# z of three tiles turned in 32x32 blocks by VectorE and regrouped by DMA through DRAM, in place of TensorE transposes

## The diff under test

In even chunks 2, 4 and 6 TensorE's transposes of z are left out. VectorE transposes z in 32x32 blocks (z_turn), SyncE stores the result to DRAM and, in the odd chunk after it, loads it so that each group of 32 partitions gets its own features; ScalarE reads it from there, and VectorE's products with u stand in that odd chunk, behind the statistics of the next tile. The loads of q and u and the store of y move by a chunk or within one. The fourth tile keeps TensorE's transposes.

```diff
--- before.py
+++ after.py
@@ -58,6 +58,7 @@
             return nc.dram_tensor(name, shape, F32).ap()
 
         q_dram = scratch("q_dram", (NT, P, NK, TILE))
+        turn_dram = scratch("turn_dram", (2 * NT, P // DH, P, TILE))
         u_dram = scratch("u_dram", (NT, P, NK, TILE))
         y_dram = scratch("y_dram", (NT, P, NK, TILE))
         g_dram = scratch("g_dram", (2, P, NK, TILE))
@@ -189,6 +190,9 @@
         g_done = sem("g_done")
         o_ready = sem("o_ready")
         zt_ready = sem("zt_ready")
+        z_turned = sem("z_turned")
+        z_turn_stored = sem("z_turn_stored")
+        z_turn_loaded = sem("z_turn_loaded")
         zg_done = sem("zg_done")
         y_done = sem("y_done")
         y_hi = sem("y_hi")
@@ -507,6 +511,22 @@
                 for j in range(2):
                     sp.dma_start(u_dram[2 * p + j][:, 2 * g_:2 * g_ + 2, :], (hb, g)[g_][:, j::2, :])\
                       .then_inc(u_stored[g_], 16)
+
+            def turn_store(n, region, stored):
+                sp.dma_start(turn_dram[n].rearrange("g p x -> p g x"), region).then_inc(stored, 16)
+
+            def turn_load(n, region, loaded):
+                for g_ in range(P // DH):
+                    own = slice(g_ * DH, (g_ + 1) * DH)
+                    sp.dma_start(region[own, :, :], turn_dram[n][g_].rearrange("(g p) x -> p g x", p=DH)).then_inc(loaded, 16)
+
...
             def store_rows(i):
 
@@ -586,6 +606,11 @@
                         load_wd(0)
                     elif c < NCP - 1:
                         next_weights(gate(1, c + 1))
+                    if p == 1 and c % 2 == 1 and c >= 3:
+
+                        sp.wait_ge(z_turn_stored, 16 * (c // 2))
+                        turn_load(NT + c // 2 - 1, half_of(rb, 0), z_turn_loaded)
+                        sp.dma_start(half_of(ra, 0), q_dram[c // 2]).then_inc(q_loaded, 16)
                     if p == 1 and c >= 1:
                         load_wd_second(c - 1)
                         load_wd(c)
@@ -598,6 +623,21 @@
                         load_x_spread(3)
                         for j in range(2):
                             sp.dma_start(half_of(ra, j), xT[:, :, (2 + j) * TILE:(3 + j) * TILE]).then_inc(xt_ready[j], 16)
+                    if p == 1 and c == 4:
+                        sp.wait_ge(w_split, splits(v_ring(1), 5))
+                        sp.dma_start(raw[:, :, :], w_o).then_inc(wo_loaded, 16)
+                    if p == 1 and c == 1:
+                        sp.dma_start(half_of(ra, 1), u_dram[0]).then_inc(u_loaded, 16)
+                    if p == 1 and c in (4, 6):
+
+                        sp.wait_ge(y_stored, 16 * (c // 2 - 1))
+                        sp.dma_start(half_of(ra, 1), u_dram[c // 2 - 1]).then_inc(u_loaded, 16)
+                    if p == 1 and c == 4:
+                        sp.dma_start(raw_down[:, :, :], y_dram[0][:, 0:2, :]).then_inc(y_loaded[0], 16)
+                        sp.dma_start(wsum[:, :, :].rearrange("p a n -> p (a n)"),
+                                     y_dram[0][:, 2:4, :].rearrange("p a n -> p (a n)")).then_inc(y_loaded[0], 16)
+                    if p == 1 and c < NCP - 1:
+                        load_ops(up(p, c + 1))
                     if p == 1 and c == 0:
 
                         sp.wait_ge(kv_added, 1 + NT)
@@ -605,30 +645,15 @@
                             sp.wait_ge(q_stored[j], 32)
                             sp.wait_ge(u_stored[j], 64)
                         sp.dma_start(half_of(ra, 0), q_dram[0]).then_inc(q_loaded, 16)
-                    s = c // 2
                     if p == 1 and c % 2 == 0 and 2 <= c <= 6:
-
-                        sp.wait_ge(o_ready, NB * s)
-                        sp.dma_start(half_of(ra, 0), q_dram[s]).then_inc(q_loaded, 16)
-                    if p == 1 and c == 4:
-                        sp.wait_ge(w_split, splits(v_ring(1), 5))
-                        sp.dma_start(raw[:, :, :], w_o).then_inc(wo_loaded, 16)
-                    if p == 1 and c == 1:
-                        sp.dma_start(half_of(ra, 1), u_dram[0]).then_inc(u_loaded, 16)
+                        sp.wait_ge(z_turned, NB * (c // 2))
+                        turn_store(NT + c // 2 - 1, half_of(ra, 0), z_turn_stored)
                     if p == 1 and c % 2 == 1 and c >= 3:
 
-                        sp.wait_ge(y_stored, 16 * s)
-                        sp.dma_start(half_of(ra, 1), u_dram[s]).then_inc(u_loaded, 16)
-                    if p == 1 and c == 3:
-                        sp.dma_start(raw_down[:, :, :], y_dram[0][:, 0:2, :]).then_inc(y_loaded[0], 16)
-                        sp.dma_start(wsum[:, :, :].rearrange("p a n -> p (a n)"),
-                                     y_dram[0][:, 2:4, :].rearrange("p a n -> p (a n)")).then_inc(y_loaded[0], 16)
-                    if p == 1 and c < NCP - 1:
-                        load_ops(up(p, c + 1))
-                    if p == 1 and c % 2 == 0 and 2 <= c <= 6:
-
-                        sp.wait_ge(y_done, NK * s)
-                        sp.dma_start(y_dram[s - 1], half_of(ra, 1)).then_inc(y_stored, 16)
+                        sp.wait_ge(y_done, NK * (c // 2))
+                        sp.dma_start(y_dram[c // 2 - 1], half_of(ra, 1)).then_inc(y_stored, 16)
+            sp.wait_ge(y_stored, 16 * (NT - 1))
+            sp.dma_start(half_of(ra, 1), u_dram[NT - 1]).then_inc(u_loaded, 16)
 
             sp.wait_ge(h_done, 3 * 2 * NCP)
             sp.wait_ge(c11_done, LAST + 1)
@@ -647,7 +672,7 @@
 
             for m in range(NK):
                 store_out(0, m, out_done_pool, m + 1)
-            sp.wait_ge(zt_ready, NK * NT)
+            sp.wait_ge(zt_ready, NK)
             sp.dma_start(gate_of(1), g_dram[1]).then_inc(g_loaded[1], 16)
             sp.wait_ge(y_done, NK * NT)
             sp.dma_start(residual(1), xT[:, :, TILE:2 * TILE]).then_inc(xt_loaded[1], 16)
@@ -1078,9 +1103,16 @@
             def zgs(s):
                 if s >= 1:
                     act.wait_ge(y_done, NK * s)
+                if s < NT - 1:
+                    act.wait_ge(z_turn_loaded, 16 * (P // DH) * (s + 1))
                 for m in range(NK):
-                    act.wait_ge(zt_ready, NK * s + m + 1)
-                    act.activation(half_of(rb, 1)[:, m, :], bank[4 + m][:, :], ACT.Identity,
+                    if s < NT - 1:
+                        source = half_of(rb, 0)[:, :, m * P:(m + 1) * P].rearrange("p g (b n) -> p g b n", b=NB)
+                        out = half_of(rb, 1)[:, m, :].rearrange("p (b g n) -> p g b n", b=NB, n=DH)
+                    else:
+                        act.wait_ge(zt_ready, m + 1)
+                        source, out = bank[4 + m][:, :], half_of(rb, 1)[:, m, :]
+                    act.activation(out, source, ACT.Identity,
                                    bias=cols[:, LNB, m:m + 1], scale=cols[:, LNG, m:m + 1]).then_inc(zg_done, 1)
 
             def wo_his(ks):
@@ -1152,7 +1184,7 @@
                         wv_his(1, range(0, 4))
                     down_his(C)
                     snapshot(up(p, c))
-                    if p == 1 and c % 2 == 0:
+                    if p == 1 and c % 2 == 1 and c >= 3:
                         zgs(c // 2 - 1)
                     if p == 1 and c == NCP - 1:
                         y_his(0)
@@ -1512,11 +1544,17 @@
 
             def z_blocks(s, blocks):
                 if s >= 1:
-                    dve.wait_ge(zt_ready, NK * s)
+                    dve.wait_ge(zg_done, NK * s)
                 else:
                     for j in range(2):
                         dve.wait_ge(q_stored[j], 32)
                 z_apply(NT + s, o_block, half_of(rb, 0), blocks)
+
+            def z_turn(s):
+                dve.wait_ge(z_normal, NB * (s + 1))
+                for b in range(NB):
+                    dve.transpose(half_of(ra, 0).rearrange("p g (m b n) -> p g m b n", m=NK, b=NB)[:, :, :, b, :],
+                                  half_of(rb, 0)[:, b, :].rearrange("p (m g n) -> p g m n", m=NK, n=DH)).then_inc(z_turned, 1)
 
             def y_products(s):
                 dve.wait_ge(u_loaded, 16 * (s + 1))
@@ -1599,6 +1637,8 @@
                     if p == 1 and c % 2 == 1:
                         ln_scale_of(NT + c // 2, o_block, lambda b: dve.wait_ge(o_ready, NB * (c // 2) + b + 1))
                     if p == 1 and c % 2 == 0:
+                        z_turn(c // 2 - 1)
+                    elif p == 1 and c >= 3:
                         y_products(c // 2 - 1)
                     if p == 0:
                         u_sums(up(p, c), (lambda: x_op_los(1)) if C == NCP - 1 else None)
@@ -1823,8 +1863,6 @@
                         if c % 2 == 1:
 
                             pe.wait_ge(z_normal, NB * ((c - 1) // 2 + 1))
-                        elif c >= 2:
-                            pe.wait_ge(zg_done, NK * (c // 2 - 1) + b + 1)
                     elif g_ == 1 and n < 4:
                         pe.wait_ge(f_added, sums(C, (5, 6, 7, 4)[n]))
                     elif n >= 4:
```

(10 more changed lines are left out.)

## The program it belongs to

```python
xn = layernorm(x)                                # x: 1 x 2048 x 512
q = k = elu(heads(xn @ Wqk + bqk))               # 16 heads of 32
v = silu(xn @ Wv + bv)
u = silu(xn @ Wu + bu)
kv = einsum('bhnd,bhne->bhde', k, heads(v))      # summed over all 2048 tokens
out = einsum('bhnd,bhde->bhne', q, kv)           # back to 2048 x 512
out = u * (layernorm_without_affine(out) * ln_g + ln_b)
s = out @ Wo + bo
g = silu((silu(xn @ w_gate.T) * (xn @ w_up.T)) @ w_down.T)
return x + s * g
```

## Where the time went without the edit

| | before |
|---|---|
| median of 3 runs (lowest to highest) | 693.19 us (691.89 to 693.71) |
| profiled execution, its own time | 692.08 us |
| its span | 690.3 us |
| TensorE busy (PE) | 680.4 us, 99% |
| VectorE busy (DVE) | 489.8 us, 71% |
| ScalarE busy (ACT) | 277.6 us, 40% |
| GpSimd busy (POOL) | 333.5 us, 48% |
| granted TensorE clock, mean | 1.00 |
| bytes moved by DMA | 163.25 MB, mean 236 GB/s, best of 40 slices 397 GB/s |
| chain that ended last | PE 89%, DVE 8%, issue 2%, DMA 1%, ACT 1% |

### One profiled run, no edit

How to read it: one execution, slowest core, us unless ns; L and a number is a source line. 1 busy time by engine, 2 the same in 40 slices (tenths; PEclk the granted TensorE clock), 3 DMA queues, 4 the chain that set the end, 5 groups by cost and what they waited for, 6 DMA issues and landing times.

```text
span 690.3 us, 10369 instructions
## 1 busy us (share of the span) xinstructions
PE 680.4 (99%) x3624; PEld 563.6 (82%) x3624; DVE 489.8 (71%) x751; ACT 277.6 (40%) x477; POOL 333.5 (48%) x310
## 2 busy tenths in 40 slices
PE   8999999999999999999999999999999999999997
PEld 7778788888887788888888878888888888888886
DVE  6795365667579568778554366878797788969884
ACT  4578744345243434345455422225042313341340
POOL 4568679696778959782000004224050404134542
PEclk9999999999999999999999999999999999999999
DMA  6159987997848667460688865649595965724683
GB/s 233 57 208 349 355 290 259 310 397 268 306 134 295 233 227 270 176 221 33 214 305 290 295 231 161 232 149 359 155 318 174 373 213 177 259 78 147 250 315 143
DMA packets 99027, 163.25 MB, mean 236 GB/s; under 512 B 9888, under 2 KB 47008, under 8 KB 96160
## 3 DMA queue, kind: packets, MB, share of 16 engines
q1 hardware_dynamic: 98976, 162.58, 67.7%
HBM read 94.12 MB, written 68.43 MB: 235 GB/s over the span
## 4 chain that ended last, share of the span: by engine, by line
PE 89%; DVE 8%; issue 2%; DMA 1%; ACT 1%; SPq 0%; POOL 0%; DVEq 0%; ACTq 0%; POOLq 0%
PE bank L1637 28%; PE bank L1639 28%; PE bank L1638 28%; PE bank L1841 2%; PE bank L1850 1%; PE bank L1771 1%; PE bank L1760 1%; DMA raw<-in_w_v 1%; DVE stats L1176 1%; DVE f L1508 1%; DVE hb L1351 1%; DVE hb L1410 1%; DVE xt_lo L1276 1%; DVE ra L1228 0%; DVE xt_lo L1531 0%
## 5 line engine op out<-in xcount | busy, mean ns | idle before, releaser
L1637 PE MATMUL bank<-xt_hi,wop_hi 128*128 128x512 f32 x352 | 138.0, 392 | 1.3 <-DVE u L1334 1.1
L1639 PE MATMUL bank<-xt_hi,wop_lo 128*128 128x512 f32 x352 | 137.0, 389 | 0.0
L1638 PE MATMUL bank<-xt_lo,wop_hi 128*128 128x512 f32 x352 | 137.0, 389 | 0.0
L1637 PE MATMUL bank<-xb_hi,wop_hi 128*128 128x512 f32 x272 | 106.6, 392 | 0.0
L1639 PE MATMUL bank<-xb_hi,wop_lo 128*128 128x512 f32 x272 | 105.9, 389 | 0.0
L1638 PE MATMUL bank<-xb_lo,wop_hi 128*128 128x512 f32 x272 | 105.9, 389 | 0.0
L741 POOL TENSOR_TENSOR hb<-hb 128x512 f32<-128x512 f32 x7 | 11.3, 1615 | 179.5 <-DVE hb L1433 179.5
L1063 ACT ACTIVATE h_hi<-hb 128x512 fp32r<-128x512 f32 x57 | 34.3, 631 | 126.1 <-DVE hb L1410 125.2
L1637 PEld LDWEIGHTS bank<-xt_hi,wop_hi 128*128 128x128 f32 x352 | 66.1, 188 | 16.3 <-DVE u L1334 2.3
L1637 PE MATMUL bank<-h_hi,wd 128*128 128x512 f32 x200 | 78.2, 391 | 0.1
L1638 PE MATMUL bank<-h_lo,wd 128*128 128x512 f32 x200 | 77.8, 389 | 0.0
(11 more groups left out here) (158 smaller groups left out, 1265.6 us busy)
## 6 DMA issues: line engine op xcount, KB each, us to landing
ops_dram<-wop_hi SPq DMA_DIRECT2D x60, 256.0 KB, 4.5
ops_dram<-wop_lo SPq DMA_DIRECT2D x60, 256.0 KB, 4.5
wop_hi<-ops_dram SPq DMA_DIRECT2D x60, 256.0 KB, 3.4
wop_lo<-ops_dram SPq DMA_DIRECT2D x60, 256.0 KB, 4.4
raw<-in_w_in SPq DMA_DIRECT2D x20, 512.0 KB, 4.1
wd<-seven_dram SPq DMA_DIRECT2D x7, 896.0 KB, 6.1
raw_down<-in_w_down SPq DMA_DIRECT2D x8, 512.0 KB, 5.5
q_dram<-rb SPq DMA_DIRECT2D x4, 1024.0 KB, 6.6
```

What stands on the lines that cost most here:

```text
L1637: pe.matmul(out, w[0], a[0], start=first, stop=False, skip_group_check=onto)
L1638: pe.matmul(out, w[0], a[1], start=False, stop=False, skip_group_check=onto)
L1639: return pe.matmul(out, w[1], a[0], start=False, stop=last, skip_group_check=onto)
```

## Measured

Slower: a run takes 4.6% more time than it did.

| | before | after |
|---|---|---|
| median | 692.54 us (691.38 to 693.71, 4 runs) | 724.97 us (721.65 to 726.89, 4 runs) |
| ratio to before | | 1.0463, 95% interval 1.0416 to 1.0511 |
| span of the profiled execution | 690.3 us | 724.5 us |
| TensorE busy (PE) | 680.4 us | 685.0 us |
| VectorE busy (DVE) | 489.8 us | 496.4 us |

A forecast was written before the change was run, and what follows sets the result against it. TensorE, busy 680.4 of 690.3 us at full clock, was taken to bound the kernel. From 693.2 us: minus 5.0 (transposes), plus 2.1 (products with u), plus 4.6 (late weights) gave 694.9 us, between 688.5 and 701.

The forecast's parts named there:

- TensorE bounds the kernel, and its 48 transposes are worth 5.0 us: TensorE, busy 680.4 of 690.3 us, loses 16 transposes of z in each of three even chunks: 1.66 us a tile, 5.0 us saved.
- A block transpose costs VectorE what any 128x512 pass costs, so the even chunks lose next to nothing: Even chunks: four block transposes, about 0.66 us each, replace VectorE's products with u (2.63 us), losing next to nothing.
- The products with u cost 0.7 us in each odd chunk, 2.1 us in all: Three odd chunks: VectorE's moved products with u delay the sum the seventh product needs, about 0.7 us each, 2.1 us lost.
- The weights come late behind 2 MB; 2 us in chunks 3 and 5, 0.6 us in chunk 7: SyncE's queue: turned z and q ahead of the second-half down weights cost 2 us in chunks 3 and 5, 0.6 in 7.
- The way to the other side: SyncE's queue: small weight transfers are served beside large ones, so only VectorE's loss stays: 690.3 us; faster was given 0.34.

## Review

### Why the prediction was wrong

The forecast was slower, 694.9 us, between 688.5 and 701; the kernel took 724.97 us, 32 us (4.6%) more than before. The main cause is that the down weights for the second half of a chunk land late, because 2 MB (turned z and q) are issued ahead of them in the same queue. Put alone into the kernel before, with no other work changed, these loads cost 17.2 us (710.50 against 693.32 us); with the weights issued ahead of them, and so also ahead of the wait for the stored z, the changed kernel takes 702.34 us instead of 724.97.

- *TensorE bounds the kernel, and its 48 transposes are worth 5.0 us.* Right: they are gone, 1.66 us a tile. But a stream that is busy 99% of the time also passes every wait on to the end, which is how three waits made 30 us.
- *A block transpose costs VectorE what any 128x512 pass costs, so the even chunks lose next to nothing.* Right: 670 ns each, and no wait for VectorE in the up groups of the even chunks.
- *The products with u cost 0.7 us in each odd chunk, 2.1 us in all.* The mechanism was right and the term too small. In the odd chunks themselves TensorE lost 0.4, 0.4 and 1.5 us. The forecast missed that VectorE stays behind into the next gate group: another 0.8 us in chunks 4 and 6 and 0.9 us near the end of chunk 7. Together 4.9 us, as much as the transposes gave. With the transfers taken out of the way as far as was tried (no trip through DRAM, y loaded later) the kernel still took 696.06 us, 1.0036 times the kernel before (1.0018 to 1.0054).
- *The weights come late behind 2 MB; 2 us in chunks 3 and 5, 0.6 us in chunk 7.* This is the step that failed, in its size. The prediction's own arithmetic had the two loads landed near 493, 3 us after the weights are needed, and it took a third off because the 8.0 us of a q load held other traffic. It should have gone the other way: in chunk 3 the q load landed only at 495.0, and the weight part that let TensorE go on at 496.7, since the weights too had to pass through DMA engines that were busy 0.95 of the time. Measured: 6.3, 13.9 and 4.3 us, 24.5 us against 4.6. In chunk 3 the loads alone make all of it (6.5 us when put into the kernel before, with nothing that holds SyncE).
- *Nothing of the even chunk's queue was counted.* The change also moves u and y into chunk 4 beside w_o. In the kernel before the DMA engines were already busy 0.99 of the time there and the weights of chunk 5 came with a wait of 0.3 us, so that there was little slack for a further MB. Without any transfer of the turned z TensorE waited 3.9 us in chunk 5; with y (1 MB) loaded two chunks later the wait was 1.4 us and the kernel 5.5 us faster. With only the 2 MB of loads added to the kernel before, and neither u nor y loaded in chunk 4, chunk 5 waited 7.9 us. The two add up to 11.8 us, near the 13.9 us of the whole change; that two piles meet in chunk 5 is read from this sum and was not tried apart.
- *The wait for the store of z was taken as satisfied.* In chunk 5 it held SyncE for 3.1 us and in chunk 7 for 9.4 us, since the store took 11.8 and 9.9 us to land. So in chunk 7, where the loads were to go out early, they went out right ahead of the weights; with the loads alone in the kernel before, which has no such store, that chunk did not wait at all. With the store issued early the waits were 6.3, 12.8 and 2.4 us, 21.5 in all, so for chunks 3 and 5 this is a side cause.
- *The clock was not counted.* Behind each wait the granted clock was at the lower of its two levels, 1.2 GHz, and matmuls started 0.43 us apart instead of 0.227: 1.5, 1.5 and 2.8 us, 5.8 us in all. Not every wait had this price: behind the 1.4 us that were left with y loaded later, and the 2.4 us in chunk 7 with the store early, no matmul was slowed.
- *The way to the other side* was that small transfers would be served beside the large ones. Here they were not: with the 2 MB of loads in front, alone in the kernel before, the median landing of a weight part went from 2.5 to 8.5 us in chunk 3.

What stays open: why 1.4 us of wait are still left in chunk 5 when the chunk before loads no more than it did. TensorE comes to these weights earlier by the transposes that it no longer does, which would fit, but this was not tried apart. Nor was the wait for the stored z removed with nothing else moved: the early store also put off the loads behind it by 3 us.

### What to carry to other kernels

A transfer is priced by what is in the queue in front of it and not by its own landing time; before moving a large load, look which small load with a deadline comes next in program order, and issue that first. Count the bytes ahead of the deadline over the whole chunk before, not only those of the lines that were moved, and read the busy share of the DMA engines in that stretch: where it is near 1 there is no slack to absorb another MB. A wait in an otherwise full TensorE stream costs its own length and, as behind the longer ones here, the slow matmuls that follow; and work taken from TensorE and given to VectorE pays only if VectorE's next result that TensorE needs isn't pushed past its due time, in the next group too.

### What the runs showed of the hardware that was not expected

The DMA engines can be full at quite different rates. In the kernel before with only the loads added, while the four loads into 32 partitions each and q move, and in the changed kernel with the weights issued first, at the end, where mostly the four loads are left, the windows view gives (window, us; granted clock, DMA share, GB/s):

```profile
488.00:491.00 3.00, 1.00 1.04 231
```

```profile
496.50:500.00 3.50, 1.00 1.04 215
```

against 364 GB/s at a share of 0.99 in the kernel before from 528.2 to 546.0, where q, w_o, the store of y and weights move. By this rate, as an estimate, 1 MB takes 4.5 us of all 16 engines (231 GB/s), where the forecast took 2.6 us from the best slice of the page before (397 GB/s). Whether the 32 partitions of each load or its 2 KB lines make it slow was not tried.

The issue itself became slower where the DMA engines were full: SyncE's eight weight transfers took 3.90 us to issue in chunk 3 before (DMA share 0.66 from 482 to 491), and 7.97 and 10.70 us in chunks 3 and 5 after the change (share 0.95 from 482 to 497, and 1.03 from 558.6 to 575.3).
